# Turning the router's gates behind two more input products, with new interleaving tables

### What is the reference?

```python
def _forward(x, ...):                       # one FFN
    h = x @ down_w + down_b                 # 256 -> 128
    logits = x @ router_w + router_b - COST_LAMBDA * cost
    probs = jax.nn.softmax(logits, axis=-1)
    topv, topi = jax.lax.top_k(probs, 2)
    gate = jax.nn.softmax(topv, axis=-1)
    ...
    # each expert e: _gelu(_gelu(h) @ w1 + b1) @ w2 + b2, weighted by its gate
    out = out + 0.1 * (_gelu(_gelu(h) @ shared_w1 + shared_b1) @ shared_w2 + shared_b2)
    out = out @ up_w + up_b
    out = out + (_gelu(x) @ core_w + core_b)
    return out

x = x + ga * _L0_attn_ref(layernorm(x) * (1 + ca) + sa, ...)
x = x + gb * _L0_ffn_ref(layernorm(x) * (1 + cb) + sb, ...)
x = x + ga * _L1_attn_ref(...)              # with the second block's own mod
x = x + gb * _L1_ffn_ref(...)
```

### What was edited?

The slot "gates" moves behind the slot of tiles 6 and 7, so that it waits for the gelu of tile 6, which frees bank F0, instead of that of tile 4. The cut after 17 slots stays, so the first 17 now hold tiles 6 and 7 and three of the shared expert's four output slots; its fourth opens the rest. The tables are new. SETUP_AHEAD1, used once, changes too.

```diff
-FFN_ORDER = ["down", (0, 1), (2, 3), 0, (4, 5), 1, "gates", SHARED, (6, 7), (8, 9), 3, (10, 11),
+FFN_ORDER = ["down", (0, 1), (2, 3), 0, (4, 5), 1, (6, 7), "gates", SHARED, (8, 9), 3, (10, 11),
              2, "norm_sums", (12, 13), 4, (14, 15), "norm_root", (16, 17), 7, "norm_rows",
              (18, 19), (20,), 5, "turn_next", 6, "core", "turn", "up"]
...
                     elif slot == "gates":
                         pe.wait_ge(*gates_made[y](blk))
-                        pe.wait_ge(*u_made[y](blk, 4))
+                        pe.wait_ge(*u_made[y](blk, 6))
...
 AHEAD0 = [5, 4, 5, 0, 0,
-          5, 1, 0, 7, 0, 6, 2,
-          0, 0, 2, 3, 0, 1, 1,
-          4, 6, 0, 4,
+          5, 1, 0, 6, 1, 6, 2,
+          0, 0, 2, 3, 0, 1, 3,
+          4, 5, 0, 3,
           ]
 AHEAD1 = [1, 7, 9, 2, 0,
-          4, 3, 3, 0, 1, 1, 1,
-          3, 2, 1, 0, 2, 0, 0,
-          1, 1, 1, 0, 0, 0, 2,
-          1, 3, 5, 2, 0, 0]
+          4, 3, 3, 0, 2, 0, 0,
+          3, 3, 1, 0, 2, 0, 1,
+          0, 1, 1, 0, 0, 0, 3,
+          0, 5, 5, 0, 0, 0]
-FIRST_AHEAD0 = [1, 1, 7, 4, 4,
-                1, 2, 0, 3, 0, 3, 5,
+FIRST_AHEAD0 = [2, 0, 7, 4, 4,
+                1, 2, 1, 2, 1, 2, 5,
                 3, 1, 5, 1, 0, 5, 4,
...
 LAST_AHEAD1 = [1, 3, 5, 8, 2,
-               4, 1, 0, 1, 7, 2, 0,
+               4, 1, 0, 1, 7, 1, 1,
                0, 2, 1, 1, 1, 0, 1,
-               2, 3, 4, 0, 3, 0, 0,
-               1, 2, 1, 0, 0, 0]
+               2, 3, 4, 1, 2, 0, 0,
+               0, 3, 1, 0, 0, 0]
```

More of the change, by code:

```diff
@@ L1795 @@
 LAST_AHEAD1 = [1, 3, 5, 8, 2,
-               4, 1, 0, 1, 7, 2, 0,
+               4, 1, 0, 1, 7, 1, 1,
                0, 2, 1, 1, 1, 0, 1,
-               2, 3, 4, 0, 3, 0, 0,
-               1, 2, 1, 0, 0, 0]
+               2, 3, 4, 1, 2, 0, 0,
+               0, 3, 1, 0, 0, 0]
 SETUP_SLOTS = [7, 2]
-SETUP_AHEAD0 = [0, 0, 1, 0, 0, 1, 0, 0, 1, 0, 0, 1, 0, 0, 1, 0, 0, 1, 0, 0, 1, 0, 0]
+SETUP_AHEAD0 = [0, 0, 1, 0, 0,
+                1, 0, 0, 1, 0, 0, 1,
+                0, 0, 1, 0, 0, 1, 0,
+                0, 1, 0, 0,
+                ]
 SETUP_AHEAD1 = [0, 0, 1, 0, 0,
[L1805 to L1808, removed]
+                1, 1, 0, 0, 1, 0, 0,
+                0, 0, 0, 1, 0, 0, 0,
+                0, 0, 0, 1, 0, 0, 0,
+                1, 4, 1, 4, 2, 2]
 NSMALL = 10
```

### What did one profiled run look like?

One profiled execution on the slowest core, in us unless ns is written; L12 is line 12 of the kernel. 1 busy time (PEld: TensorE's weight loads), 2 busy tenths in 40 slices (PEclk: granted clock), 3 DMA queues, 4 the chain that ended last, 5 costly groups with the idle time before them and its releaser, 6 DMA issues.

```text
span 1842.9 us, 29422 instructions
## 1 busy us (share of the span) xinstructions
PE 1585.4 (86%) x10204; PEld 1117.0 (61%) x10204; DVE 1263.8 (69%) x3416; ACT 735.8 (40%) x1288; POOL 256.9 (14%) x358
## 2 busy tenths in 40 slices
PE   4777976898998889898898889988998989898968
PEld 3564654566666666556665666656665666665646
DVE  4795884588666976678665986669666786655642
ACT  0314421463444434363343634453343634435432
POOL 2150230013100230013100230003200131000000
PEclk8797987999999999999999999999999999999989
DMA  5131120012110111012110111002101111000010
GB/s 235 32 113 24 55 52 12 1 33 64 35 35 14 55 41 35 24 33 63 35 35 14 38 46 46 24 16 63 50 15 36 27 58 35 24 24 12 1 35 12
DMA packets 70273, 73.87 MB, mean 40 GB/s; under 512 B 4821, under 2 KB 63207, under 8 KB 69354
## 3 DMA queue, kind: packets, MB, share of 16 engines
q1 hardware_dynamic: 66666, 59.28, 10.0%
q0 software_dynamic: 3456, 12.58, 3.6%
HBM read 54.01 MB, written 5.26 MB: 32 GB/s over the span
## 4 chain that ended last, share of the span: by engine, by line
PE 64%; DVE 20%; issue 9%; ACT 5%; POOL 1%; DMA 0%; SPq 0%; DVEq 0%; POOLq 0%; ACTq 0%
PE F L1665 13%; PE F L1689 13%; PE A L1428 10%; DVE area_s L1110 3%; PE F L1708 3%; PE A L1496 2%; PE A L1584 2%; PE A L1593 2%; PE F L1428 2%; PE A L1604 2%; PE A L1513 2%; PE A L1518 2%; PE F L1692 2%; PE F L1721 1%; DVE area_s L1089 1%
## 5 line engine op out<-in xcount | busy, mean ns | idle before, releaser
L1689 PEld LDWEIGHTS F<-ffn_w,u_ring 128*128 128x128 f32 x2688 | 332.0, 192 | 79.5 <-issue 58.4
L1689 PE MATMUL F<-ffn_w,u_ring 128*128 128x128 f32 x2688 | 354.6, 278 | 12.2 <-issue 6.8
L1665 PE MATMUL F<-gl,ffn_w 128*128 128x512 f32 x672 | 340.5, 633 | 25.3 <-issue 13.5
L890 ACT ACTIVATE u_ring<-F,ffn_c 128x512 f32<-128x512 f32 x336 | 225.5, 689 | 239.0 <-PE F L1665 237.1
L1665 PEld LDWEIGHTS F<-gl,ffn_w 128*128 128x128 f32 x672 | 122.6, 201 | 154.7 <-issue 94.3
L1320 DVE SCALAR_TENSOR_TENSOR fo<-F,gates,fo 128x128 f32<-128x128 f32 x448 | 125.8, 344 | 108.4 <-PE F L1689 105.1
L1428 PE MATMUL A<-hT,w_in 128*128 128x128 f32 (+1 forms) x704 | 155.0, 370 | 0.0
L709 POOL DMA_DIRECT2D x<-x x24 | 21.0, 874 | 846.0 <-DVE x L1054 653.0
L1428 PEld LDWEIGHTS A<-hT,w_in 128*128 128x128 f32 x704 | 98.7, 198 | 40.9 <-issue 40.7
L1428 PE MATMUL A<-lin_w,hT 128*128 128x512 f32 (+1 forms) x256 | 100.0, 519 | 25.9 <-DVE lst L1238 21.8
L1110 DVE TENSOR_TENSOR_SCAN area_s<-area_v,ident 128x256 f32<-128x256 f32 x96 | 94.4, 1043 | 0.0
(11 more groups left out here) (247 smaller groups left out, 2786.6 us busy)
## 6 DMA issues: line engine op xcount, KB each, us to landing
area_v<-decays SPq DMA_DIRECT2D x24, 512.0 KB, 3.7
x<-x POOLq DMA_DIRECT2D x24, 512.0 KB, 4.6
x<-gate_bias SPq DMA_DIRECT2D x21, 512.0 KB, 3.6
eb<-decays SPq DMA_DIRECT2D x64, 128.0 KB, 3.1
ffn_w<-in_ffn_w SPq DMA_DIRECT2D x2, 3232.0 KB, 17.1
x<-in_x SPq DMA_DIRECT2D x8, 512.0 KB, 3.7
ygq<-decays SPq DMA_DIRECT2D x8, 512.0 KB, 4.1
out<-x SPq DMA_DIRECT2D x8, 512.0 KB, 2.9
```

The costliest lines, as they stand in the source:

```text
L890: act.activation(u[j % RING][:, :], F[j % 2][:, :], ACT.Gelu, bias=ffn_c[y][:, col:col + 1]).then_inc(u_made[y].sem, 1)
L1665: pe.matmul(F[j % 2][:, :], w[:, c0:c0 + P], gl[:, :], start=True, stop=True).then_inc(hid_raw[y].sem, 1)
L1689: last = pe.matmul(F[2 + n % 2][:, t], u[j % RING][:, t], w[:, c0:c0 + L], start=(j == js[0]), stop=(j == js[-1] and not shared))
```

### How fast was the old version?

| What | Value |
| --- | --- |
| Time, median of 3 (range) | 1847.53 us (1846.13 to 1847.68) |
| Profiled execution, its time and its span | 1844.69 us, 1842.9 us |
| TensorE products, weight loads (share of the span) | 1585.4 us (86%), 1117.0 us (61%) |
| VectorE | 1263.8 us (69%) |
| ScalarE | 735.8 us (40%) |
| GpSimd | 256.9 us (14%) |
| Chain that ended last | TensorE 64%, VectorE 20%, issue 9%, ScalarE 5% |
| Granted TensorE clock, 700 to 785 / 785 to 910 / 910 to 997 us | 1.00 / 0.95 / 1.00 |

### Did it help?

Change in run time: -1.2%.

The kernel after takes 1824.35 us (median of 4 runs, 1818.07 to 1825.2) against 1846.83 us (median of 4), a ratio of 0.9883 with a 95% interval of 0.9853 to 0.9913. Each experiment's ratio is to the kernel before as run beside it (medians 1846.86 us for the first four, 1843.17 us for the last two), without two of its executions in the slow state, 2179.05 and 2653.96 us at mean clocks of 0.71 and 0.56. The profiled execution took 1818.07 us, the fastest of the four; its span is 1816.3 us. TensorE is busy 1577.5 us (87%) for the same 10204 products that took 1585.4 us before.

What follows compares the result with a forecast made beforehand. TensorE, busy 86% of the span, was taken to bound the kernel. The terms -15 - 4 - 4 + 3 sum to -20 us, giving 1827.5 us, range 1810 to 1848.

Steps and rivals of the forecast that it cites:

- 4 us in all for the clock: Shortly after the gates' hole, eight output products take 3.44 us, not 1.97; half of that 1.5 us gained, 6 x 0.7.
- The filled wait by itself: First stage, TensorE's 3.4 us wait for the gates: moved passes and earlier gates save about 2.5 us, 6 x 2.5 = 15 us.
- The turn of the iteration: Loop's end: with tiles 6 and 7 moved before the 2.76 us idle, 0.7 us gained for 6 iterations, 4 us.
- the copy of the turned gates behind two gelus: Second stage, ScalarE: two gelus ahead of the copy delay the shared expert about 0.5 us, 6 x 0.5 = 3 us lost.
- The forecast's way to a slower kernel: Gate work delays attention products, the slow stretch only moves, extra gelus hold the shared expert: about 1855 us; slower given 0.14.

Runs made afterwards that it cites:

- The order alone: New order of slots and new wait for tile 6 in the kernel before, with all its old tables; 1848.89 us, ratio 1.001.
- the tables alone: All new tables in the kernel before, with its old order of slots and old wait; 1853.05 us, ratio 1.0041.
- with AHEAD0 added: The kernel after with the new order, new wait and new AHEAD0, all other tables as before; 1832.65 us, ratio 0.9947.

### Why was the prediction right, and where its steps failed?

The time of 1824.35 us lies 3 us below the forecast 1827.5 us. The direction, and the wait for the gates as the place, were right. The parts of the sum were sized wrongly, and that their errors cancelled is luck.

**The main cause is TensorE's clock.** In the kernel before, TensorE stood 3.4 us for the gates in the first stage of each loop iteration, and in the 29.3 us behind that wait its granted clock was 0.88 on average. After the change the two moved tiles and the new tables fill the wait down to 0.58 us, the clock behind it is 1.00, and the stretch takes 26.0 us. Repeating 16 products in that wait in the kernel before, useless work that moves nothing, shortened the wait to 1.59 us and gave the same clock of 1.00, the same 26.0 us for the same products as before, and 1821.7 us in all. Putting the shared expert's four output slots back in one row left the clock there at 1.00 (1821.08 us), so their split is not the cause. So the clock is worth 3.3 us in each of five iterations; in the first the stretch gained 1.7 us with the change, and nothing with the repeated products. The prediction had counted only 4 us in all for the clock, half of what one group of slow products lost; measured are some 18 us. It overlooked that the products right behind the gates ran slowly as well: eight took 1.91 us, where they take 1.06 us at full clock.

```profile
884.32 1.91 PE L1507 MATMUL A<-xs,state 128*128 128x128 f32 x8
```

The clock fell twice in that stretch: at the end of the wait (883.5 us), and again at 893.8 us, where no wait stands just ahead. With the wait filled both falls were gone; why the second came is open. The Trainium skill, "TensorE: Matmul & The Clock Gate", section "What's actually happening", says that a clock gate gives one of two rates by how busy TensorE has been of late; this case's rows agree as to the two rates, with a granted clock of 0.50 while eight output products took 3.44 us (893.8 to 897.2 us) and 1.00 where the same eight took 1.97 us.

**The filled wait by itself gave little.** The prediction counted 15 us for it, 2.5 us an iteration. Shown was 1.1 us: the stretch up to the gates went from 28.9 to 27.8 us, because VectorE sets when the gates come. The two moved tiles left the stretch behind the gates, where TensorE's busy time is 24.4 us instead of 26.0 us with the repeated products, but that stretch stayed 26.0 us long: VectorE now makes the gates and weighs the first expert ahead of th, an operand of the attention that GpSimd then scales, and TensorE waits 1.47 us for th. That this order on VectorE is the reason is read from the trace and was not tried by itself.

**A new loss was not foreseen.** Earlier in the same stage the new table has TensorE stand 2.32 us instead of 1.66 us; behind it the clock falls, and the part takes 52.1 us instead of 51.2 us in five of the six iterations. With products repeated in that wait the part took 51.2 us and the stage 104.9 us, which shows it: about 1 us an iteration. The time of the whole kernel did not fall with them (1825.27 us), as the second stage got longer at a lower clock.

**The turn of the iteration gave nothing.** The prediction counted 4 us for tiles 6 and 7 moved ahead of the 2.76 us of idle at the end of each iteration. The idle stayed (2.74 us), and so did the low clock behind it (0.50 from 774.4 to 781.2 us after the change), and the stage did not get shorter.

**The second stage lost nothing.** The prediction had counted 3 us for the copy of the turned gates behind two gelus. The shared expert waits 0.77 us instead of 0.72 us, and the stage takes 102.1 us instead of 102.3 us.

Together: 1.0 - 1.1 - 3.3 = -3.4 us an iteration, of which 2.3 us are the clock's after the new loss and 1.1 us the filled wait's; with the first iteration's 2.8 us that makes some 20 us over six. The order alone came to 1848.89 us and the tables alone to 1853.05 us: neither gives the gain. With the order alone the first stage took 107.1 us instead of 109.3 us, and the second stage lost the same 2.2 us at a lower clock. Why the clock fell there stays open; with AHEAD0 added most of that loss was gone (102.5 to 103.1 us) while AHEAD1 was still the old one.

The forecast's way to a slower kernel, by gate work that holds up the attention and a slow stretch that only moves, was half there: VectorE's gate work did delay the attention's operand, by 1.47 us of TensorE's waiting, but that only took back what the two moved tiles had freed in the same stretch. The low clock did move in part, to the wait of 2.32 us. The 1855 us that the forecast gave for it is not added up from its parts.

### What carries over to other kernels?

A short wait of a busy TensorE is priced by the products behind it too: read the granted clock of the stretch that follows, and not only the idle time. Before reordering to fill a wait, repeat products in it: if that alone makes the kernel faster and the granted clock behind it rises, the clock is what is at stake. A new interleaving can open another wait with a price of its own (here 2.32 us, which cost 1.0 us), so compare stretches cut at equal events and not the sums over the run.

### What did the runs show of the hardware that was not expected?

The same TensorE work with the same waits ran at either clock. With the new order of slots and all old tables, behind the same 1.73 us wait in the second stage, four products of the linear attention took 1.76 us:

```profile
771.07 0.66 PE L1616 MATMUL A<-ident,tz 128*128 128x128 f32 x4
773.46 1.76 PE L1428 MATMUL A<-lin_w,hT 128*128 128x256 f32 x4 [1.73 <-DVE lst L1238]
```

and in the kernel before 1.13 us:

```profile
762.18 0.66 PE L1616 MATMUL A<-ident,tz 128*128 128x128 f32 x4
764.57 1.13 PE L1428 MATMUL A<-lin_w,hT 128*128 128x256 f32 x4 [1.73 <-DVE lst L1238]
```

Within one trace it is the same. In the kernel after, the 2.32 us wait of the third iteration was followed by 16 products in 2.82 us. In the first iteration a wait of 2.31 us at the same place was followed by the same 16 in 1.95 us:

```profile
407.36 0.66 PE L1475 MATMUL A<-ident,xs 128*128 128x128 f32 x4 [2.31 <-DVE xs L1173]
408.19 1.95 PE L1428 MATMUL A<-hT,w_in 128*128 128x128 f32 x16
```

So the wait ahead of a stretch does not by itself tell which clock the stretch gets. Executions of one kernel differ in the same way, and their times follow the clock: the kernel before took 1836.52 us at a mean clock of 0.946 and 1854.32 us at 0.935, the kernel with the order alone 1832.73 us at 0.946 and 1859.0 us at 0.930. Differences of 1% between single executions of such a kernel say little. Within one trace the first stages of iterations two to six repeated to 0.2 us where the clock was the same; second stages did so less well (102.3 and 103.8 us, both at 0.95, with products repeated in the 2.32 us wait).
